# Pivot steps of a batched 16x16 solve on VectorE: split products with a factor column, or one fused product of all columns

## The diff under test

Each step now has four operations: the products of all remaining columns and 15 rows in one fused operation (element of column k, times the reciprocal as a per-partition scalar, times the pivot row), the subtraction in the next column, the subtraction in all the rest, and the next reciprocal. The factor column is gone, and so are the splits of products and subtractions. The reciprocals are stored in another order, so the last product is written in two operations.

```diff
--- before.py
+++ after.py
@@ -224,7 +224,6 @@
         pv = within("second", [128, 2, HH, SYSW])
         sysm = within("second", [SYSP, 2 * T - 1, SYSW])
         prod = [within("second", [SYSP, (T - 1) * (SYSW - 1)]) for _ in range(2)]
-        mult = within("second", [SYSP, T - 1])
         piv = within("second", [SYSP, 2 * T - 1])
         xsol = within("second", [SYSP, T, RH])
         vals = within("second", [128, 2, HH * HALVES * PAIRS, 2, RH])
@@ -1220,49 +1219,34 @@
 
 
                 dve.wait_ge(S["ld_sys"], 16)
-                near = far = None
-
-                def subtract(lo, hi):
+
+                def subtract(k, lo, hi):
 
                     part = sysm[:, k:k + T - 1, lo:hi]
                     return v.tensor_tensor(part, part, prod_of[:, :, lo - k:hi - k], ALU.subtract)
 
-                def multiply(lo, hi):
-
-                    return done(v.tensor_tensor(prod_of[:, :, lo - k - 1:hi - k - 1], bc(mult, 2, hi - lo),
-                                                bc(sysm[:, k, lo:hi], 1, T - 1), ALU.mult))
-
+                inv = done(v.reciprocal(piv[:, 0:1], sysm[:, 0, 0:1]))
                 for k in range(T):
                     n = SYSW - k - 1
-                    part = min(4, n // 3)
-                    first, second, third = k + 1, k + 1 + part, k + 1 + 2 * part
-                    at = k + T if k + 1 < T else k
+                    prod_of = prod[k % 2][:, 0:(T - 1) * n].rearrange("p (t k) -> p t k", t=T - 1)
                     if k:
-                        dve.wait_ge(S["dve_chain"], near)
-                        column = done(subtract(k, k + 1))
-
                         dve.wait_ge(S["row_moved"], k)
-                        subtract(first, second)
-                        dve.wait_ge(S["dve_chain"], column)
-                    inv = done(v.reciprocal(piv[:, at:at + 1], sysm[:, k, k:k + 1]))
-                    if k:
-                        dve.wait_ge(S["dve_chain"], far)
-                        subtract(second, third)
+                        dve.wait_ge(S["pivot_ready"], k)
                     dve.wait_ge(S["dve_chain"], inv)
-                    factors = done(v.tensor_tensor(mult, sysm[:, k + 1:k + T, k],
-                                                   piv[:, at:at + 1].broadcast_to([SYSP, T - 1]), ALU.mult))
-                    if k:
-                        subtract(third, SYSW).then_inc(S["pivot_ready"], 1)
-                    dve.wait_ge(S["dve_chain"], factors)
-                    prod_of = prod[k % 2][:, 0:(T - 1) * n].rearrange("p (t k) -> p t k", t=T - 1)
-                    near = multiply(first, third)
-                    if k:
-                        dve.wait_ge(S["pivot_ready"], k)
-                    far = multiply(third, SYSW)
-                k = T
-                dve.wait_ge(S["dve_chain"], far)
-                link(subtract(T, SYSW))
-                v.tensor_tensor(xsol, sysm[:, T - 1:, T:], bc(piv[:, T - 1:], 2, RH), ALU.mult).then_inc(S["solved"], 1)
+                    products = done(v.scalar_tensor_tensor(
+                        prod_of, bc(sysm[:, k + 1:k + T, k], 2, n), piv[:, k:k + 1], bc(sysm[:, k, k + 1:], 1, T - 1),
+                        ALU.mult, ALU.mult))
+                    dve.wait_ge(S["dve_chain"], products)
+                    if k == T - 1:
+                        break
+                    column = done(subtract(k + 1, k + 1, k + 2))
+                    subtract(k + 1, k + 2, SYSW).then_inc(S["pivot_ready"], 1)
+                    dve.wait_ge(S["dve_chain"], column)
+                    inv = done(v.reciprocal(piv[:, k + 1:k + 2], sysm[:, k + 1, k + 1:k + 2]))
+                link(subtract(T, T, SYSW))
+                v.tensor_tensor(xsol[:, 0], sysm[:, T - 1, T:], piv[:, T - 1:T].broadcast_to([SYSP, RH]), ALU.mult)
+                v.tensor_tensor(xsol[:, 1:], sysm[:, T:, T:], bc(piv[:, 0:T - 1], 2, RH), ALU.mult)\
+                    .then_inc(S["solved"], 1)
 
             tokens()
             attention0()
```

## The computation

```python
kn = k_h / jnp.maximum(jnp.linalg.norm(k_h, axis=-1, keepdims=True), 1e-12)
gram = jnp.einsum('bhtk,bhsk->bhts', kn, kn)
P = jnp.eye(Tt, dtype=jnp.float32) + jnp.exp(jnp.clip(temp * gram, -20.0, 20.0))
Pv = jnp.linalg.solve(P, v_h)
y = jnp.einsum('bhts,bhsk->bhtk', A, Pv)
```

## Baseline

| | before |
|---|---|
| time, median of 3 runs | 129.94 us (129.53 to 130.51) |
| the profiled execution: time, span of its slowest core | 130.63 us, 128.8 us |
| VectorE busy in the span | 65.9 us (51%), 289 instructions |
| TensorE busy | 105.5 us (82%), idle matmuls included |
| the chain that ended last | PE 67%, DVE 20%, DMA 5%, ACT 3% |
| of it, lines 1228 and 1232 (subtractions and products) | 6% and 5% |
| idle matmuls (line 366) that waited for the solve | 10.2 us |

### One profiled run, no edit

How to read it: one execution, slowest core, us unless ns; L and a number is a source line. 1 busy time by engine, 2 the same in 40 slices (tenths; PEclk the granted TensorE clock), 3 DMA queues, 4 the chain that set the end, 5 groups by cost and what they waited for, 6 DMA issues and landing times.

```text
span 128.8 us, 2889 instructions; the slowest of 8 cores (125.1 to 128.8 us)
## 1 busy us (share of the span) xinstructions
PE 105.5 (82%) x1154; PEld 77.6 (60%) x1154; DVE 65.9 (51%) x289; ACT 42.7 (33%) x101; POOL 4.4 (3%) x14
## 2 busy tenths in 40 slices
PE   7379999899999989899998200297999999999950
PEld 7258798695456657688886100296667554565720
DVE  2601457060353257441741999998623247637641
ACT  2100826115431168245714012127511531113600
POOL 2000000011100000000000000001000210000000
PEclk9999999959999999999999955558999999999999
DMA  3999999999999996000031499999999100000000
GB/s 101 202 264 321 369 331 335 340 329 346 341 329 328 308 359 249 11 0 0 8 46 51 75 176 215 331 412 358 329 324 401 80 0 0 0 0 3 5 0 15
DMA packets 6501, 24.76 MB, mean 192 GB/s; under 512 B 2084, under 2 KB 3762, under 8 KB 4312
## 3 DMA queue, kind: packets, MB, share of 16 engines
q1 hardware_dynamic: 6120, 24.12, 59.3%
q10 hardware_dynamic: 368, 0.46, 1.2%
HBM read 24.38 MB, written 0.20 MB: 191 GB/s over the span
## 4 chain that ended last, share of the span: by engine, by line
PE 67%; DVE 20%; DMA 5%; ACT 3%; issue 2%; SPq 0%; DVEq 0%; ACTq 0%
PE psum L366 12%; PE psum L559 11%; PE psum L531 9%; DVE second_l L1228 6%; PE psum L525 5%; DVE second_l L1232 5%; DMA second_l<-tok_w 5%; PE psum L541 4%; PE psum L385 3%; PE psum L631 2%; PE psum L437 2%; DVE second_l L1252 1%; PE psum L614 1%; ACT hid L828 1%; DVE first_l L1068 1%
## 5 line engine op out<-in xcount | busy, mean ns | idle before, releaser
L366 PE MATMUL psum<-idle 128*64 128x128 bf16 x319 | 26.0, 244 | 10.2 <-DVE second_l L1228 10.2
L366 PEld LDWEIGHTS psum<-idle 128*64 128x64 bf16 x319 | 23.3, 127 | 12.2 <-DVE second_l L1228 10.4
L559 PE MATMUL psum<-second_l,hid_t 128*64 128x192 f32 x192 | 17.7, 329 | 0.5 <-DVE hid_t L1076 0.4
L768 ACT ACT_TABLE_LOAD x12 | 15.4, 1283 | 2.5 <-issue 2.3
L559 PEld LDWEIGHTS psum<-second_l,hid_t 128*64 128x64 f32 x192 | 13.4, 137 | 4.0 <-issue 2.5
L531 PE MATMUL psum<-first_l,xm 128*64 128x384 f32 x64 | 12.1, 499 | 0.0
L1076 DVE COPY hid_t<-psum 128x384 f32<-128x384 f32 x16 | 8.8, 552 | 5.6 <-PE psum L541 5.5
L1087 DVE SCALAR_TENSOR_TENSOR acc<-psum,gts,acc 128x192 f32<-128x192 f32 x16 | 6.6, 414 | 9.7 <-PE psum L559 9.6
L1228 DVE TENSOR_TENSOR second_l<-second_l 96x60 f32<-96x60 f32 (+13 forms) x61 | 11.6, 211 | 0.0
L828 ACT ACTIVATE hid<-first_l 128x384 f32<-128x384 f32 x8 | 4.2, 523 | 14.2 <-DVE first_l L1068 14.2
L531 PEld LDWEIGHTS psum<-first_l,xm 128*64 128x64 f32 x64 | 3.9, 136 | 7.7 <-issue 7.7
(11 more groups left out here) (226 smaller groups left out, 129.5 us busy)
## 6 DMA issues: line engine op xcount, KB each, us to landing
first_l<-w_l SPq DMA_DIRECT2D x8, 1152.0 KB, 22.3
second_l<-w_l SPq DMA_DIRECT2D x8, 1152.0 KB, 22.1
first_l<-b SPq DMA_DIRECT2D x4, 384.0 KB
att<-att_pack SPq DMA_DIRECT2D x1, 1478.0 KB, 36.9
second_l<-tok_w SPq DMA_DIRECT2D x2, 288.0 KB, 6.8
second_l<-att_pack SPq DMA_DIRECT2D x1, 439.5 KB
late<-late_consts SPq DMA_DIRECT2D x1, 368.0 KB, 9.1
second_l<-x_pack SPq DMA_DIRECT2D x1, 198.0 KB, 3.2
```

Of the source, the lines that this page charges most:

```text
L366: mm(bk[0:64, 384:512], idle[:, 0:64], idle[:], start=True, stop=True)
L559: last = mm(bank[6 + s % 2][64 * h:64 * h + TOK, 0:D], hid_t[:, m % 2, i, 64 * h:64 * h + 64], w[:, s % 2, 3 * h + i, :], start=i == 0, st ...
L768: f(unused[:, loaded[0]:loaded[0] + 1], idle[:, 0:1], func)
```

## A guess before measuring

VectorE's chain bounds the solve: 15 steps of 1.05 us, 15.8 in all, save about 0.65 us; the first factor column saves 0.2, the last product adds 0.07, a second write 0.1. About 0.7 less gives 129.3 us, range 128.5 to 130.3.

## On the chip

Change in run time: +1.6%.

| | before | after |
|---|---|---|
| time, median of 4 runs | 129.74 us (129.46 to 130.51) | 132.26 us (132.0 to 134.85) |
| ratio, with its 95% interval | | 1.0164 (1.0104 to 1.0224) |
| VectorE busy in the profiled span, instructions | 65.9 us, 289 | 64.9 us, 228 |
| first reciprocal of the solve to the start of the last write of its solution | 17.46 us | 19.20 us |

The account below looks back on a forecast made before the run.

Parts of the forecast that it names:

- VectorE alone sets the end in the solve: In the solve the chain of waits stays on VectorE, 16.45 us for 15 steps, so every nanosecond of a step counts.
- nothing behind the solve changes: The program after the solve was to take as long as before; no size was put on it.
- 0.02 for the wait for the reciprocal: In each solve step, the fused product was to start 0.02 us after the reciprocal it waits for.
- The form itself: The four-operation step: 0.58 + 0.029n us with n columns left, 15.8 us for 15 steps, about 0.65 less than before.
- a step with 22 columns left: One solve step at n = 22, by the estimate of 0.58 + 0.029n us for n columns left.
- the subtraction of the rest: In each solve step, the subtraction in the remaining columns was put at 0.15 + 0.014n us, n columns left.
- The cost of the fused operation: Each fused product in the solve was to cost about 0.219 us plus 1.0 ns per element.
- The rival that was named: Fused operation at 1.5 ns per element adds 1.9 us, giving about 131.1 us; slower by over 1% had chance 0.12.
- ScalarE's row copy has a whole step of time: In the solve, ScalarE's copy of the row has a whole step to finish; no cost was put on it.

## Afterwards

### Why the prediction was wrong

The kernel became slower by 1.6%, about 2.1 us, against a forecast of 0.7 us less (the medians are 132.26 us after and 129.74 before). The prediction costed a step of the new solve by its operations and two waits of 0.02 us each. The main cause of the loss is the idle time that a wait instruction between reciprocal and product adds to 15 steps, 1.46 us in all.

- **That VectorE alone sets the end in the solve was right.** The solve took 1.74 us longer, most of the 2.1 us of the measurement.
- **That nothing behind the solve changes held on five of eight cores only.** There the rest of the program took 39.4 to 39.5 us, as before. On the three others it took 41.0 us, because TensorE's granted clock fell to 1.2 GHz for a while just behind the solve. The same showed on two cores when only the row copy's wait was moved (solve of 18.76 us) and on one when five more instructions stood ahead of the solve (19.20 us), but on none of the 24 cores of the kernel before (17.46 us), of the one with a single wait in front of the product (17.36 us) and of the one with the waits in the opposite order (17.71 us). That the longer solve is the cause, and that this makes up the 0.4 us that the solve leaves over, is likely but not shown.
- **The step that failed is "0.02 for the wait for the reciprocal".** The fused product has three waits: for the row copy, for the last subtraction, and for the reciprocal. Two of them, those for the subtraction and the reciprocal, stand in a wait instruction of their own in front of the product, so that after each reciprocal VectorE's queue first clears that instruction (0.05 us, behind 0.04 of issue) and then issues the product (0.04 us). The idle time is 0.133 us in each step after the first, which has one wait and 0.036. That is 15 x 0.097 = 1.46 us, the main cause: with the product left to one wait the solve fell from 19.20 to 17.36 us, and with the same three waits in the opposite order, so that the wait instruction ran before the reciprocal ended, to 17.71 us. The count of waits was in the diff and was not costed.
- **A second loss was not foreseen: one stall of 0.37 us beyond the usual idle time.** It lies in the twelfth step, 13.8 us after the start of the solve and 12.9 us with the waits in the opposite order, so it does not go by the time. It goes by the place in VectorE's instruction stream: with five more wait instructions ahead of the solve, and a step of five instructions, it came one step earlier on every core. With the product left to one wait, and so no wait instructions in the solve, no stall showed. Its cause stays open. The idle time and the stall together are 1.83 us, and the form of four operations gives 0.10 back.
- **The form itself was over-valued by 0.6 us.** From first to last product the loop was to fall from 16.45 to 15.8 us (the prediction's own terms, unrounded, add up to 15.66); with one wait it took 16.40 (88.06 less 71.66). No large term was wrong: a step with 22 columns left was costed at 1.22 us and took 1.285 (74.262 less 72.977), of which the two waits took 0.03 more than was put for them (0.035 us each in place of 0.02), the subtraction of the rest 0.02 more and the product 0.01 more. Fewer operations bought little, because in the kernel before hardly any was exposed: on core 7, 121 of the 125 operations behind the solve's first start before their predecessor's end, by 0.06 to 0.09 us, while two of the four new operations start 0.035 us after the end of the one before.
- **The cost of the fused operation was right**: 0.575 us for 345 elements and 0.342 for 120, against 0.564 and 0.339. The rival that was named, a fused operation of 1.5 ns per element that ends at 131.1 us, did not happen; that the time came out on its side of the forecast has the other cause told above.
- **That ScalarE's row copy has a whole step of time was right, but its wait was not free**: moved away alone, it shortened the wait instruction from 0.05 to 0.02 us and the solve by 0.44 us. The chain of waits names ScalarE as releaser of the stall; that is an inference, refuted by the stall that stayed when this wait was moved (0.48 us idle), and by the row copy that the product needs having ended 1.4 us ahead of it.

The Trainium skill, Perfetto Trace Analysis, section Per-engine timelines, describes what fits the 0.05 and 0.04 us: a VectorE instruction's own wait is held in a queue behind the decode, while an instruction that the sequencer handles alone must finish before the next one is decoded. Its section Identifying Dependency Chains adds that an instruction waiting on multiple engines may have EventSemaphore instructions with the additional conditions in front of it, and the trace agrees (line 1235 in 15 steps of 16); with the wait for ScalarE's copy moved away, the product had one too, though both its conditions then came from VectorE.

### What to carry to other kernels

On a chain of small dependent operations, count the waits in front of each operation beside the operations. Give the operation that follows the newest result only that wait; put older conditions on an instruction earlier in the chain, or write them behind it: here the wait written first stayed on the operation, and the wait instruction with the others then ran while the newest result was still being made. And compare a fused form with what its predecessor hides: an operation whose condition is met early costs less than its duration, one that waits for the operation just before it costs all of it and the hop.

### What the runs showed of the hardware

- A wait instruction with two conditions on VectorE's path took 0.05 us and one with a single condition 0.02, each with about 0.08 us of issue around it; written so that it ended just before the reciprocal did, the same instruction left 0.036 us idle, as much as no wait instruction.
- In this solve an operation that waits for the one just before it starts 0.035 us after its end, where one whose condition was met earlier overlaps its predecessor by 0.06 to 0.09. The Trainium skill, VectorE: DVE Perf Modes, section The DRAIN you can't avoid, says of semaphores between chained copies that "the semaphore costs nothing extra here"; in this chain it is different, and the measurement decides.
- VectorE stalled for about 0.37 us once, at a fixed place of its instruction stream, on all eight cores, and only where the wait instructions stood in the solve. The Trainium skill, Runtime: NRT & Kernel Launch, section Instruction fetch mechanics, describes instruction memory that is refilled in 16 KiB blocks, at a cost that is mostly hidden; whether this place is the edge of such a block, no run here shows. On the slowest core of the changed kernel the loads of instructions nearest to the stall in the trace start 17.2 us before it and 4.2 us after it began.
- After TensorE had sat idle for 1.7 to 2.8 us behind its burst of idle matmuls, the granted clock fell to 1.2 GHz on six cores of three of these kernels, which cost each 1.4 to 1.6 us. Idle times of up to 2.6 us passed on other cores without it.
